# Last stage of a gated-convolution and slot-attention layer: residual added in PSUM, loops unrolled, keys in four pieces, dummy matmuls

### What is the reference?

```python
def _mha(q, k, v, Wq, bq, Wk, bk, Wv, bv, Wo, bo):
    qh = (q @ Wq + bq).reshape(Bq, Lq, H, dh)
    kh = (k @ Wk + bk).reshape(Bq, -1, H, dh)
    vh = (v @ Wv + bv).reshape(Bq, -1, H, dh)
    scores = jnp.einsum('bqhd,bkhd->bhqk', qh, kh) / jnp.asarray(np.sqrt(dh), q.dtype)
    attn = jax.nn.softmax(scores, axis=-1)
    out = jnp.einsum('bhqk,bkhd->bqhd', attn, vh).reshape(Bq, Lq, Dm)
    return out @ Wo + bo
...
    out = _mha(x, o, o, c_Wq, c_bq, c_Wk, c_bk, c_Wv, c_bv, c_Wo, c_bo)
...
x = _layernorm(x + _L0_attn_ref(x, ...))
x = _layernorm(x + _L0_ffn_ref(x, ...))
```

### What does the change do?

The residual (`x1_in`) is multiplied by the identity into the output's PSUM group, with the bias row behind it, ahead of the two products. The separate sum `cres` and its semaphore are gone; moments and normalised output read the PSUM bank. ScalarE, GpSimd and VectorE are unrolled. The keys are made in four pieces of four batches, from bank 6, the last three in VectorE's steps 0 to 2, and the reciprocal comes ahead of the moments. TensorE runs six matmuls that nothing reads in each of the steps 0 to 3.

```diff
@@ sync
                 if has(0):
-                    wait(sp, c_res, t - 1)
+                    wait(sp, c_ops, t - 1)
@@ tensor
-            mm(bank[0][:, 0:S * B], ident, slot("c_bk")...)
+            mm(bank[6][:, 0:S * B], ident, slot("c_bk")...)
...
-                    if t in (0, EARLY_B):
-                        pe.wait_ge(c_kb, 1 + (t > 0))
+                    if t % EARLY_B == 0:
+                        pe.wait_ge(c_kb, t // EARLY_B + 1)
                     wait(pe, c_sub, t)
...
+                    if t < 4:
+                        keep_warm(6)
                 if has(-3):
 
-                    _, pc = later(j, p, -3)
-                    pe.wait_ge(c_pT, t - 2)
-                    pe.wait_ge(c_vo, t - 2)
-                    wait(pe, c_res, t - 4)
+                    jc, pc = later(j, p, -3)
+                    wait(pe, c_y, t - 4)
+                    if t == 3:
+                        pe.wait_ge(c_kb, B // EARLY_B)
+                    pe.wait_ge(l_x1[pc], 16 * (jc + 1))
                     for h in range(2):
                         o = bank[6 + pc][:, h * D:(h + 1) * D]
+                        mm(o, ident, x1_in[:, pc, h * D:(h + 1) * D], start=True, stop=False)
+                        mm(o, ones_bf[:, :], row_parts[:, ROW_C:ROW_C + D], start=False, stop=False)
+                        if h == 0:
+                            pe.wait_ge(c_pT, t - 2)
+                            pe.wait_ge(c_vo, t - 2)
                         for c in range(2):
-                            mm(o, cPT[:, pc, c, h * P:(h + 1) * P], vo[:, pc, c, :], start=(c == 0), stop=False)
-                        final = mm(o, ones_bf[:, :], row_parts[:, ROW_C:ROW_C + D], start=False, stop=True)
+                            final = mm(o, cPT[:, pc, c, h * P:(h + 1) * P], vo[:, pc, c, :], start=False, stop=(c == 1))
                     final.then_inc(c_ops, 1)
@@ scalar
                     for h in range(2):
-                        final = nc.scalar.activation(y_out[:, p, h, :], cres[:, p, h, :], ACT.Identity,
+                        final = nc.scalar.activation(y_out[:, p, h, :], bank[6 + p][:, h * D:(h + 1) * D], ACT.Identity,
                                                      bias=cnb[:, p, h:h + 1], scale=crstd[:, p, h:h + 1])
                     final.then_inc(c_y, 1)
 
-            steps(act, combine, 6, 2, 0, B + 4)
+            for t in range(B + 4):
+                combine(t // 2, t % 2, lambda k: 0 <= t + k < B)
@@ vector
             keys(0, EARLY_B)
-            keys(EARLY_B, B)
...
-                if has(-3):
-
-                    jc, pc = later(j, p, -3)
-                    dve.wait_ge(c_ops, t - 2)
-                    dve.wait_ge(l_x1[pc], 16 * (jc + 1))
-                    wait(dve, c_y, t - 4)
-                    tt(cres[:, pc, :, :].rearrange("p h d -> p (h d)"), bank[6 + pc][:, 0:2 * D],
-                       x1_in[:, pc, :], ALU.add).then_inc(c_res, 1)
-                if has(-3):
-                    moments(cres[:, pc, :, :], t - 3, c_res, c_bn)
                 if has(-1):
                     dve.wait_ge(c_sum, t)
                     nc.vector.reciprocal(crec[:, pb, :], csum[:, pb, :]).then_inc(c_rec, 1)
+                if t < B // EARLY_B - 1:
+                    keys((t + 1) * EARLY_B, (t + 2) * EARLY_B)
+                if has(-3):
+
+                    _, pc = later(j, p, -3)
+                    wait(dve, c_mv, t - 3)
+                    moments(bank[6 + pc][:, 0:2 * D].rearrange("p (h d) -> p h d", h=2), t - 3, c_ops, c_bn)
...
-            steps(dve, combine, 6, 2, 0, B + 3)
+            for t in range(B + 3):
+                combine(t // 2, t % 2, lambda k: 0 <= t + k < B)
```

More of the change, by code:

```diff
@@ L288, in build @@
         cPT = part_of([2, 2, N])
-        cres = part_of([2, 2, D])
         y_out = part_of([2, 2, D])
@@ L789, in _ @@
             final.then_inc(e_pe, 1)
-            mm(bank[0][:, 0:S * B], ident, slot("c_bk").to_broadcast([P, S * B]), start=True, stop=False)
+            mm(bank[6][:, 0:S * B], ident, slot("c_bk").to_broadcast([P, S * B]), start=True, stop=False)
             queries(7)
             pe.wait_ge(e_chain, 9)
-            mm(bank[0][:, 0:S * B], slot("c_Wk"), eo2[:, :, :].rearrange("p s b -> p b s"), start=False,
+            mm(bank[6][:, 0:S * B], slot("c_Wk"), eo2[:, :, :].rearrange("p s b -> p b s"), start=False,
                stop=True).then_inc(e_pe, 1)
@@ L1121, in combine @@
                     tt(cnb[:, pc, :], cnmean[:, pc, :], crstd[:, pc, :], ALU.mult).then_inc(c_nb, 1)
-            steps(pool, combine, 6, 2, 0, B + 3)
+            for t in range(B + 3):
+                combine(t // 2, t % 2, lambda k: 0 <= t + k < B)
         @block.vector
@@ L1407, in keys @@
             def keys(b0, b1):
-                heads = bank[0][:, b0 * S:b1 * S].rearrange("p (b s) -> p b s", s=S)
+                heads = bank[6][:, b0 * S:b1 * S].rearrange("p (b s) -> p b s", s=S)
                 tt(kb[:, b0:b1, :, :], heads.unsqueeze(2).to_broadcast([P, b1 - b0, HT, S]),
```

### What did one profiled run look like?

One profiled execution on the slowest core, in us unless ns is written; L12 is line 12 of the kernel. 1 busy time (PEld: TensorE's weight loads), 2 busy tenths in 40 slices (PEclk: granted clock), 3 DMA queues, 4 the chain that ended last, 5 costly groups with the idle time before them and its releaser, 6 DMA issues. The chain is left out here.

```text
span 310.0 us, 6908 instructions
## 1 busy us (share of the span) xinstructions
PE 280.9 (91%) x2062; PEld 239.3 (77%) x2062; DVE 242.1 (78%) x616; ACT 160.9 (52%) x382; POOL 170.7 (55%) x228
## 2 busy tenths in 40 slices
PE   1899899999999999999999879999989779989981
PEld 0757799999999999999998768885736458777761
DVE  3786899999999999999998556764464567999971
ACT  2220446545565654555555467672467324676763
POOL 2131688888888988888898420000100433767683
PEclk9999999999999999999999999999999857999998
DMA  7456014343344343334332004542000001222231
GB/s 247 152 184 227 2 34 139 135 121 99 124 152 152 122 149 86 117 135 152 135 118 68 20 24 138 193 137 70 0 2 2 0 0 35 85 79 78 87 104 51
DMA packets 18939, 30.66 MB, mean 99 GB/s; under 512 B 2467, under 2 KB 14886, under 8 KB 18918
## 3 DMA queue, kind: packets, MB, share of 16 engines
q1 hardware_dynamic: 18918, 30.40, 30.4%
HBM read 26.19 MB, written 4.20 MB: 98 GB/s over the span
## 5 line engine op out<-in xcount | busy, mean ns | idle before, releaser
L1078 POOL TENSOR_TENSOR shared<-shared 128x768 f32<-128x768 f32 x16 | 29.4, 1840 | 11.0 <-DVE shared L1302 10.8
L1302 DVE TENSOR_TENSOR shared<-psum,A_i 128x384 f32<-128x384 f32 x64 | 32.5, 549 | 3.0 <-PE psum L555 2.4
L1072 POOL TENSOR_TENSOR shared<-shared 128x768 f32<-128x768 f32 x16 | 29.5, 1844 | 6.6 <-DVE shared L1261 5.8
L1302 DVE TENSOR_TENSOR shared<-psum,A_r 128x384 f32<-128x384 f32 x64 | 31.2, 549 | 0.3
L1080 POOL TENSOR_TENSOR shared<-shared 128x768 f32<-128x768 f32 x16 | 29.1, 1821 | 0.2
L619 PE MATMUL psum<-dft_i_sb,shared 128*128 128x128 f32 x192 | 25.4, 282 | 1.9 <-ACT shared L921 1.3
L1108 POOL TENSOR_TENSOR shared<-shared,crec 128x512 f32<-128x512 f32 x16 | 16.9, 1058 | 18.1 <-DVE crec L1450 18.1
L608 PE MATMUL psum<-main_sb,shared 128*128 128x128 f32 x192 | 25.8, 279 | 1.1 <-POOL shared L1072 1.1
L619 PEld LDWEIGHTS psum<-dft_i_sb,shared 128*128 128x128 f32 x192 | 22.6, 191 | 3.7 <-issue 2.4
L608 PEld LDWEIGHTS psum<-main_sb,shared 128*128 128x128 f32 x192 | 24.0, 191 | 1.7 <-POOL shared L1072 1.5
L921 ACT ACTIVATE shared<-psum,main_sb 128x256 f32<-128x256 f32 x48 | 19.2, 472 | 10.5 <-PE psum L597 10.5
(11 more groups left out here) (204 smaller groups left out, 803.0 us busy)
## 6 DMA issues: line engine op xcount, KB each, us to landing
exp_sb<-experts SPq DMA_DIRECT2D x16, 768.0 KB, 4.3
xT_sb<-xT SPq DMA_DIRECT2D x16, 128.0 KB, 2.2
x_sb<-x SPq DMA_DIRECT2D x16, 128.0 KB, 2.1
x_scratch<-x_sb SPq DMA_DIRECT2D x16, 128.0 KB, 1.7
tokens_in<-x_scratch SPq DMA_DIRECT2D x16, 128.0 KB, 2.0
x_sb<-x_scratch SPq DMA_DIRECT2D x16, 128.0 KB, 2.0
out<-shared SPq DMA_DIRECT2D x16, 128.0 KB, 1.7
shared<-bias SPq DMA_DIRECT2D x4, 256.0 KB, 2.6
```

The source lines that it names most:

```text
L1072: tt(g_sb[:, :, :, :].rearrange("p c h n -> p c (h n)"), y_sb[:, :, :, :].rearrange("p c h n -> p c (h n)"), u_sb[:, pb, :, :], ALU.mult). ...
L1078: tt(Y_r[:, :, :], rr[:, :, :], ii[:, :, :], ALU.subtract).then_inc(s_Y, 1)
L1302: last = tt(o[:, q, :], bank[b + q][:, 0:CH], a[:, q, :], ALU.mult)
```

### What were the times without the change?

| what | value |
|---|---|
| time, median of 3 runs | 312.06 us (311.71 to 312.14) |
| the profiled execution's own time | 311.81 us |
| its span | 310.0 us |
| PE, DVE busy over the span | 280.9 us, 242.1 us |
| ACT, POOL busy over the span | 160.9 us, 170.7 us |
| first score matmuls (L809) of the stage | at 244.3 us |
| PE, DVE busy in 272 to 284 us | 11.04, 11.28 of 12 us |
| last normalised output (L1018) | at 306.97 us, 0.88 us |

### What happened to the run time?

New time over old: 1.0536, so slower.

| kernel | median | runs | ratio to before, 95% interval |
|---|---|---|---|
| before | 312.05 us | 311.71 to 312.14 (4) | |
| changed | 328.45 us | 327.28 to 330.63 (4) | 1.0536 (1.0472 to 1.0599) |

The profiled execution of the changed kernel took 330.63 us (span 328.8 us), the one of before 311.81 us (span 310.0 us).

What follows compares the result with a forecast made beforehand. The prediction took a loop of waits through TensorE and ScalarE, closing once per step at about 4.7 us, to decide. 312 us, plus 21 for lost steps, minus 3 at start and end, gave 330 us, 80% range 321 to 338.

Steps and rivals of the forecast that it cites:

- The ring: Last stage, each step: TensorE's output block waits for ScalarE's normalised write of two batches earlier; about 4.7 us a step.
- output block, with two more fp32 matmuls: TensorE in the last stage: two added fp32 matmuls, about 0.25 us each, lengthen the output block from 1.2 to 1.7 us.
- transposes, until ScalarE's first copy: After TensorE's output block: transposes take 0.66 us, then 0.11 us until ScalarE's copy starts.
- first to second copy: ScalarE in a last-stage step: 0.49 us from the first copy to the second.
- second copy to the end of the write: ScalarE in a last-stage step: 1.65 us from the second copy to the end of the normalised output's write.
- back to TensorE: From the end of ScalarE's write to TensorE's next output block: 0.06 us.
- How often it is paid: From step 5 on: some 11 steps lose 1.6 us each, the last three, without exponential, about 1.3 us each; plus 21 us.
- the shorter keys: Start of the last stage: the first score waits for 0.65 us less of keys.
- the full clock in the first steps: First five steps: about 2.5 us shorter if the dummy matmuls hold the clock, after the dummies' own cost in step 3.
- at the end: End of the kernel: the last residual addition on VectorE, 0.45 us, is gone.
- TensorE's clock with a 30% idle engine: TensorE about 70% busy per step; should the clock fall to half there, the kernel would take over 345 us.
- The way to the other side: ScalarE's write runs ahead of TensorE's output block: step 2.8 us, VectorE's need without the addition; kernel 306 us.

### Why was the prediction right: a new ring through ScalarE, and one turn of it per step?

**The main cause.** TensorE must now wait, ahead of every output block, until ScalarE has written the normalised output of two batches earlier, because that write reads the same PSUM bank and no copy of the output exists any more. ScalarE does it last in its step, behind two copies that themselves wait for TensorE. With nothing changed but that write moved to the front of ScalarE's step, the kernel took 308.98 us instead of 328.45; with it moved ahead of the exponential alone, 322.17 us. The prediction named this wait and forecast 330 us (321 to 338); 328.45 us was measured.

**The ring, term by term.** It was forecast at 4.7 us a step from the trace of before and measured 4.43 us.

| term | forecast | measured |
|---|---|---|
| output block, with two more fp32 matmuls | 1.7 | 281.11 to 282.77: 1.66 |
| transposes, until ScalarE's first copy | 0.66 + 0.11 | 282.77 to 283.40: 0.63 |
| first to second copy | 0.49 | 283.40 to 283.90: 0.50 |
| second copy to the end of the write | 1.65 | 283.90 to 285.49: 1.59 |
| back to TensorE | 0.06 | 285.49 to 285.54: 0.05 |

The transposes came out 0.14 us too large: in the step used for the forecast, where TensorE's weight loads had waited 0.20 us for GpSimd just before, they are recorded with 0.66 us and the copy follows 0.11 us later; in the changed kernel it is 0.60 and 0.03 us. The write is 0.06 us shorter since it reads PSUM (0.81 against 0.87 us for the pair). The 0.25 us forecast for each added fp32 matmul is what the runs show: the output block takes 1.66 us with both and 1.16 us in the kernel that left the residual on VectorE.

**How often it is paid.** Forecast: some 11 steps with 1.6 us more each and three with 1.3 us, 21.5 us, entered as 21. Measured from output block to output block in the two profiled executions: the turn of 4.43 us comes twelve times (258.94 to 312.15 us), where the kernel before took 3.13 us (259.57 to 297.08), so 15.7 us. The last two turns took 9.4 us against 5.75 before, 3.7 us more. Of these 19.4 us in all, 1.6 us belong to a dip of the clock: from 312 to 316 us the granted clock was 0.58, and the turn that began there lasted 5.49 us, the one behind it 3.92. The kernel without dummies had no such dip, and both turns took 3.92 us. So the waits alone cost 17.8 us where 21 were forecast; the term that was mis-sized is the loss of a full step, 1.3 us instead of 1.6 (and 1.05 instead of 1.3 in a step without the exponential).

**What stood against it.** Forecast: 0.65 us from the shorter keys, about 2.5 us from the full clock in the first steps and 0.45 us at the end; these add up to 3.6 us, entered as 3. The stretch from the first scores to the maximum of step 4 became 3.30 us shorter. Its parts: the first maximum followed the first scores after 0.76 us instead of 1.43, so 0.67 us for the keys. The prediction had the first score waiting for the keys; the trace of before shows those scores starting at 244.31 us while VectorE still made keys until 245.8, and it was the first maximum that waited. The other 2.63 us are only half the dummies' (1.36 us, by the kernel without them). Without dummies the half clock still came, but later, at 249.1 us, 4.5 us behind the first scores instead of 1.5, so that the second scores ran at full speed (0.71 us at 246.85), and it rose again sooner, at 255.9 us, 11.3 us behind the first scores against 15.2 before. What moved these two times is not shown; each is from one execution. At the end nothing was gained: from the last output block on it took 7.24 us against 7.17, as the block with the two added matmuls is longer by about what VectorE's addition had taken.

**How near the sum came.** The forecast was 18 us more, and the two spans differ by 18.8 us: 19.4 of waits and dip, 3.3 less at the start of the stage, 0.1 more at the end, and 2.67 us that the profiled execution had lost before the stage began. Neither those 2.67 us nor the dip's 1.6 us was forecast; without them it would have been 14.6 us. That the time came within 2 us of 330 is in part luck; that the wait and its path were right is not.

**TensorE's clock with a 30% idle engine.** The forecast was that it holds at about 70% busy. It did from 264 to 312 us (TensorE was busy 33.34 of 48 us at clock 1.00), with one idle time of 1.3 us a step, and fell once near the end.

**The way to the other side.** The prediction gave 306 us for the case that the write runs ahead of the output block because its scale and shift come earlier. They were early, and it did not help: in the changed kernel a shift was ready at 280.92 us, and the write that uses it began at 284.68, in its turn on ScalarE. With the write put first in ScalarE's step the kernel took 308.98 us: VectorE's 2.8 us a step are not reached because TensorE's own work, 3.06 us, ends later, where the two added fp32 matmuls count.

The Trainium skill (Perfetto Trace Analysis, "Identifying Performance Opportunities") says that the same gap repeating on the engine that should be full can mean that there are too few buffers. This trace agrees as to the sign (1.30 and 1.31 us ahead of the output block in two steps running); here the gap went away with the same two banks, once the reader gave them back sooner. On the clock, the page "TensorE: Matmul & The Clock Gate" (Part 1) of the Trainium skill has it gated down where the engine has been idle; the runs agree: without the dummies the scores behind an idle time of 2.01 us took 1.23 us, those before it 0.71 us. Further on in the same kernel an idle time of 1.75 us left the clock at 1.00.

### What carries over to other kernels?

When an intermediate copy is removed, ask who read the copy: that reader now holds the producer's bank, and its place in its own engine's order decides when the bank comes free. Walk the ring once in the trace of before, from the producer's start through every in-order engine back to it; here that gave 4.7 us for 4.43 before anything was run. If the ring is longer than the step, move the freeing instruction to the front of its engine's step first: it took 19.5 us off this kernel, while the saved VectorE instruction was 0.41 us long and the step fell by less: 3.06 us with the write first, against 3.15 before the change and 3.27 with the addition back on VectorE.

### What did the runs show of the hardware?

- A pair of ScalarE writes of 128x128 took 0.81 us from PSUM and 0.87 us from SBUF.
- The granted clock went from full to half at 245.8 us in the kernel before, 0.8 us into an idle time of TensorE of 2.18 us; at 249.1 us in the kernel without dummies, 1.5 us into one of 2.01 us; and at 312.6 us in the changed kernel, 0.5 us after one of 1.75 us had ended. Behind an idle time of 1.75 us in the kernel without dummies it stayed full, and it held from 264 to 312 us in the changed kernel with one of 1.3 us in each step and 33.34 of 48 us busy.
- Two more fp32 matmuls of 128x128x128 made TensorE's output block 0.50 us longer, 0.25 us each (1.66 us from its start to the transposes, against 1.16 us with the residual on VectorE). The step with them took 3.06 us once the wait was gone, below the 3.15 us of before.
